# One stacked matmul per score bank in an attention kernel with relative positions

## The diff under test

`qa`, `qb` and `kk` are replaced by one stack `qs` for the queries and one stack `ks` for the keys, of 128 rows each: 48 rows of q (leading part, leading part, remainder; in `ks` the k rows beside them are leading part, remainder, leading part), the maximum in row 48, eight rows of height terms (four leading, four remainders) in rows 49 to 56, and the 64 rows of width terms (leading and remainder). A key chunk of 128 keys covers only four image rows, so only four of the 32 height terms are needed at a time: after the two score matmuls of a unit, SyncE overwrites rows 49 to 56 of that head with those of the next chunk, from DRAM (`next_h`, 28 in each group). The q, k and relative parts are first stored to DRAM (`save_qk`, `save_w`, `save_h`) and the stacks filled from there. The maxima are computed from a separate pair of stacks, `qm` and `km`, of 80 rows. SyncE's program now goes unit by unit: it waits for the scores of the unit, issues the rewrite, and then one piece of the filling.

```diff
-MAXROW = 32
-RELROW = (64, 96)
-
-N_AK = 6
-N_B = 4
+QROWS = 3 * HD
+MAXROW = QROWS
+HROW, KH = MAXROW + 1, P // W
+WROW = 64
+M_W, M_H, M_ROWS = HD, HD + W, HD + W + H
+
+N_M, N_S = 4, 9
+N_QK = 6
...
+PLACE_AT = [[min(next(u for u in range(UNITS) if ("turn", j) in sum(BODY[s][u], [])) + 1, UNITS - 1)
+             for j in range(HPG - 1)] for s in range(GPR)]
...
-        qa = [sb(f"qa{p}", [P, HPG, T], F32R) for p in range(2)]
-        qb = [sb(f"qb{p}", [P, HPG, T], F32R) for p in range(2)]
-        kk = [sb(f"kk{p}", [P, HPG, T], F32R) for p in range(2)]
+        d_q = nc.dram_tensor("d_q", [QROWS, HPG, T], F32, kind="Internal").ap()
+        d_k = nc.dram_tensor("d_k", [QROWS, HPG, T], F32, kind="Internal").ap()
+        d_w = nc.dram_tensor("d_w", [2, W, HPG, T], F32, kind="Internal").ap()
+        d_h = nc.dram_tensor("d_h", [2, CHUNKS, 2, KH, HPG, T], F32, kind="Internal").ap()
+
+        qs = [sb(f"qs{p}", [P, HPG, T], F32R) for p in range(2)]
+        ks = [sb(f"ks{p}", [P, HPG, T], F32R) for p in range(2)]
+        qm, km = sb("qm", [P, HPG, T], F32R), sb("km", [P, HPG, T], F32R)
...
-            def fill_stacks(p, done):
-
-                def head(j):
-                    for dst, src in ((qa[p][0:HD, j, :], qk_a[j:GC:HPG, :]), (qa[p][HD:2 * HD, j, :], qk_a[j:GC:HPG, :]),
-                                     (kk[p][0:HD, j, :], qk_a[GC + j:P:HPG, :]),
-                                     (kk[p][HD:2 * HD, j, :], qk_b[GC + j:P:HPG, :]),
-                                     (qa[p][RELROW[0]:RELROW[0] + 32, j, :], rel_a[0][j:P:HPG, :]),
-                                     (qa[p][RELROW[1]:RELROW[1] + 32, j, :], rel_a[1][j:P:HPG, :])):
-                        sp.dma_start(dst.bitcast(F32), src).then_inc(ak_placed[j], 16)
-
-                sp.wait_ge(qkb_ready, done + 1)
-                for j in range(HPG):
-                    head(j)
-                q = slice(0, GC)
-                rel = [slice(r, r + 32) for r in RELROW]
-                for dst, src in ((qb[p][0:HD], qk_b[q, :]), (qb[p][HD:2 * HD], qk_b[q, :]),
-                                 (qb[p][rel[0]], rel_b[0][:]), (qb[p][rel[1]], rel_b[1][:])):
-                    sp.dma_start(dst.bitcast(F32), src).then_inc(b_placed, 16)
+            def place_m(j, half):
+
+                if half == 0:
+                    sp.dma_start(qm[0:HD, j, :].bitcast(F32), qk_a[j:GC:HPG, :]).then_inc(m_placed[j], 16)
+                    sp.dma_start(km[0:HD, j, :].bitcast(F32), qk_a[GC + j:P:HPG, :]).then_inc(m_placed[j], 16)
+                else:
+                    sp.dma_start(qm[M_W:M_W + W, j, :].bitcast(F32), rel_a[0][j:P:HPG, :]).then_inc(m_placed[j], 16)
+                    sp.dma_start(qm[M_H:M_H + H, j, :].bitcast(F32), rel_a[1][j:P:HPG, :]).then_inc(m_placed[j], 16)
+
+            def save_qk(n):
+
+                q, k = slice(0, GC), slice(GC, P)
+                rows = slice(HD * n, HD * n + HD)
+                q_part, k_part = (qk_a, qk_a, qk_b)[n], (qk_a, qk_b, qk_a)[n]
+                sp.dma_start(d_q[rows].rearrange("c j t -> (c j) t"), q_part[q, :]).then_inc(qk_saved, 16)
+                sp.dma_start(d_k[rows].rearrange("c j t -> (c j) t"), k_part[k, :]).then_inc(qk_saved, 16)
+
+            def save_w(a):
+                sp.dma_start(d_w[a].rearrange("w j t -> (w j) t"), (rel_a, rel_b)[a][0][:]).then_inc(w_saved, 16)
+
+            def save_h(p, a):
+                sp.dma_start(d_h[p, :, a].rearrange("c h j t -> c (h j) t"), (rel_a, rel_b)[a][1][:]).then_inc(h_saved, 16)
+
+            def place_k(p, j, done):
+                sp.wait_ge(qk_saved, 16 * N_QK * (done + 1))
+                sp.dma_start(ks[p][0:QROWS, j:j + 2, :].bitcast(F32), d_k[:, j:j + 2]).then_inc(s_placed, 16)
+
+            def place_q(p, j):
+                sp.dma_start(qs[p][0:QROWS, j:j + 2, :].bitcast(F32), d_q[:, j:j + 2]).then_inc(s_placed, 16)
+
+            def place_w(p, j):
+                sp.dma_start(qs[p][WROW:P, j, :].bitcast(F32), d_w[:, :, j].rearrange("a w t -> (a w) t")).then_inc(s_placed, 16)
+
+            def place_h(p, done):
+
+                sp.wait_ge(h_saved, 16 * 2 * (done + 1))
+                sp.dma_start(qs[p][HROW:HROW + 2 * KH, :, :].bitcast(F32), d_h[p, 0].rearrange("a h j t -> (a h) j t")).then_inc(s_placed, 16)
+
+            def next_h(p, c, j):
+                sp.dma_start(qs[p][HROW:HROW + 2 * KH, j, :].bitcast(F32),
+                             d_h[p, c + 1, :, :, j].rearrange("a h t -> (a h) t")).then_inc(h_placed[j], 16)
 
             def place_max(j, p, turn_no, i):
                 read(sp, turn_no, i)
-                sp.dma_start(qb[p][MAXROW:MAXROW + 1, j, :].bitcast(F32), mrow[:, j, :]).then_inc(max_placed[j], 16)
+                sp.dma_start(qs[p][MAXROW:MAXROW + 1, j, :].bitcast(F32), mrow[:, j, :]).then_inc(max_placed[j], 16)
 
             def pack():
...
+                    place_m(0, 0)
+                    place_m(0, 1)
+                    for u in range(UNITS):
+                        c, j = u // HPG, u % HPG
+                        if c < CHUNKS - 1:
+
+                            sp.wait_ge(scores_ready, i * (GPR * UNITS * 2) + 2 * (s * UNITS + u) + 2)
+                            next_h(s % 2, c, j)
+                        if u < 2 * (HPG - 1):
+                            place_m(1 + u // 2, u % 2)
+                        if u == 6:
+                            sp.wait_ge(qkb_ready, group + 2)
+                        if u in (6, 7, 8):
+                            save_qk(u - 6)
+                        if u in (9, 10):
+                            save_w(u - 9)
+                        if u in (11, 12):
+                            save_h(p, u - 11)
+                        if u in (13, 15):
+                            place_k(p, u - 13, group + 1)
+                        if u in (14, 16):
+                            place_q(p, u - 14)
+                        if u == 17:
+                            sp.wait_ge(w_saved, 16 * 2 * (group + 2))
+                        if u in (17, 18, 19, 20):
+                            place_w(p, u - 17)
+                        if u == 21:
+                            place_h(p, group + 1)
+                        if u == 22 and s % GPI == 2:
+                            read(sp, BODY_NO[s, ("norm", 1)], i)
+                            pack()
...
+                        for turned in range(HPG - 1):
+                            if u == PLACE_AT[s][turned]:
+                                place_max(turned, p, BODY_NO[s, ("turn", turned)], i)
...
-            def scores_for_max(arg, p, group, no, i):
+            def scores_for_max(arg, group, no, i):
                 j, n = arg
                 if n == 0:
-                    pe.wait_ge(ak_placed[j], 16 * N_AK * (group + 1))
+                    pe.wait_ge(m_placed[j], 16 * N_M * (group + 1))
                 dst = bank_for(no, i)
-                nc.tensor.matmul(dst[:], qa[p][:, j, P * (n // 2):P * (n // 2) + P], kk[p][:, j, HALF * (n % 2):HALF * (n % 2) + HALF],
+                nc.tensor.matmul(dst[:], qm[0:M_ROWS, j, P * (n // 2):P * (n // 2) + P],
+                                 km[0:M_ROWS, j, HALF * (n % 2):HALF * (n % 2) + HALF],
...
-                    pe.wait_ge(b_placed, 16 * N_B * (group + 1))
+                    pe.wait_ge(s_placed, 16 * N_S * (group + 1))
                 if c == 0 and half == 0:
                     pe.wait_ge(max_placed[j], 16 * (group + 1))
+                if c and half == 0:
+                    pe.wait_ge(h_placed[j], (group * (CHUNKS - 1) + c) * 16)
                 exps(i * (2 * GPR * UNITS) + n + 1 - BANKS)
                 cols = slice(HALF * half, HALF * half + HALF)
-                for m, stack in enumerate((qa[p], qb[p])):
-                    last = nc.tensor.matmul(ps_s[n % BANKS][:], kk[p][:, j, P * c:P * c + P], stack[:, j, cols],
-                                            start=m == 0, stop=m == 1)
-                last.then_inc(scores_ready, 1)
+                nc.tensor.matmul(ps_s[n % BANKS][:], ks[p][:, j, P * c:P * c + P], qs[p][:, j, cols],
+                                 start=True, stop=True).then_inc(scores_ready, 1)
```

More of the change, by code:

```diff
@@ L188, in two_blocks @@
             "p (n m r) -> p n m r", n=2 * LAYERS, m=3)
-        onehot = att[:, 0, :]
+        onehot, onehot_m = att[:, 0, :], rel_b[1][:]
         ps_s = [psum(f"ps_s{n}", [P, HALF]) for n in range(BANKS)]
@@ L205, in two_blocks @@
         rest_ready, q2_ready, q3_ready, q_doubled = (sem(n) for n in ("rest_ready", "q2_ready", "q3_ready", "q_doubled"))
-        rel_a_ready, b_placed = sem("rel_a_ready"), sem("b_placed")
-        ak_placed = [sem(f"ak_placed{j}") for j in range(HPG)]
+        rel_a_ready = sem("rel_a_ready")
+        m_placed = [sem(f"m_placed{j}") for j in range(HPG)]
+        qk_saved, w_saved, h_saved, s_placed = (sem(n) for n in ("qk_saved", "w_saved", "h_saved", "s_placed"))
+        h_placed = [sem(f"h_placed{j}") for j in range(HPG)]
         max_ready = sem("max_ready")
```

(88 more changed lines are left out.)

## The program it belongs to

```python
def _gn(v, G=32, eps=1e-05):                       # group norm without weights, over H, W and 6 channels
    g = v.reshape(B_, H_, W_, G, C_ // G)
    m = jnp.mean(g, axis=(1, 2, 4), keepdims=True)
    s = jnp.var(g, axis=(1, 2, 4), keepdims=True)
    return ((g - m) / jnp.sqrt(s + eps)).reshape(v.shape)

# _L0_conv_ref, with B, H, W, DIM, NH = 8, 32, 32, 192, 12 and HD = 16; _L1_conv_ref computes the same
qkv = x @ qkv_w.T + qkv_b
qkv = qkv.reshape(b, h * w, 3, NH, HD).transpose(2, 0, 3, 1, 4).reshape(3, b * NH, h * w, HD)
q, k, v = (qkv[0], qkv[1], qkv[2])
attn = jnp.einsum('bqc,bkc->bqk', q * scale, k)
rel_h = jnp.einsum('bhwc,hkc->bhwk', r_q, Rh)
rel_w = jnp.einsum('bhwc,wkc->bhwk', r_q, Rw)
attn = (attn.reshape(b * NH, h, w, h, w) + rel_h[:, :, :, :, None] + rel_w[:, :, :, None, :]).reshape(b * NH, h * w, h * w)
attn = jax.nn.softmax(attn, axis=-1)
out = attn @ v
return out @ proj_w.T + proj_b

x = x + _L0_conv_ref(_gn(x), ...)
x = x + _L1_conv_ref(_gn(x), ...)
```

## Baseline

| what | value |
| --- | --- |
| time, median of 3 runs | 4287.64 us (4273.89 to 4289.26) |
| the profiled execution | 4277.18 us, its span 4275.4 us |
| TensorE (PE) busy | 4117.0 us, 96% of the span |
| VectorE (DVE) busy | 2786.4 us, 65% |
| ScalarE (ACT) busy | 2046.6 us, 48% |
| GpSimd (POOL) busy | 407.8 us, 10% |
| chain that ended last | PE 90%, DVE 5%, DMA 2% |
| mean granted TensorE clock | 0.965 of full |
| transfers on the main queue | 226.43 MB, 26.8% of the 16 DMA engines' span |

### Profiler output for the unedited kernel

One profiled execution on the slowest core, in us unless ns is written; L12 is line 12 of the kernel. 1 busy time (PEld: TensorE's weight loads), 2 busy tenths in 40 slices (PEclk: granted clock), 3 DMA queues, 4 the chain that ended last, 5 costly groups with the idle time before them and its releaser, 6 DMA issues.

```text
span 4275.4 us, 81554 instructions
## 1 busy us (share of the span) xinstructions
PE 4117.0 (96%) x27603; PEld 2510.2 (59%) x27603; DVE 2786.4 (65%) x4762; ACT 2046.6 (48%) x3423; POOL 407.8 (10%) x192
## 2 busy tenths in 40 slices
PE   3999999999999999999999999999999999999998
PEld 1555655656656665656555666565656556656665
DVE  4766666666657666676666667666666666667665
ACT  0245454554545445454544555455454444545444
POOL 3010001000100010010000100010010001000100
PEclk6799999999999999999999999999999999999999
DMA  3212332133223322322232223212422232223222
GB/s 92 53 36 44 78 51 54 36 72 62 39 59 62 61 42 51 76 41 53 57 59 53 41 65 66 54 36 59 74 39 54 46 67 56 39 68 61 53 42 46
DMA packets 134189, 234.72 MB, mean 55 GB/s; under 512 B 45700, under 2 KB 86684, under 8 KB 133724
## 3 DMA queue, kind: packets, MB, share of 16 engines
q1 hardware_dynamic: 114320, 226.43, 26.8%
q10 hardware_dynamic: 19404, 2.41, 0.5%
HBM read 23.95 MB, written 14.14 MB: 9 GB/s over the span
## 4 chain that ended last, share of the span: by engine, by line
PE 90%; DVE 5%; DMA 2%; issue 1%; ACT 1%; SPq 0%; POOL 0%; ACTq 0%; DVEq 0%; POOLq 0%
PE ps_s L855 32%; PE ps_m L831 19%; PE ps_u L866 18%; PE ps_m L823 9%; PE ps_m L789 4%; DVE mx L608 3%; PE ps_m L885 2%; PE ps_m L798 2%; DMA rsum<-rec_b 1%; PE ps_m L838 1%; PE ps_m L871 1%; DVE rel_b L603 1%; PE ps_m L754 1%; ACT rel_a L459 1%; PE ps_m L778 1%
## 5 line engine op out<-in xcount | busy, mean ns | idle before, releaser
L498 ACT ACTIVATE probs<-ps_s 128x512 f32<-128x512 f32 x3072 | 1793.1, 598 | 1611.8 <-PE ps_s L855 1035.4
L608 DVE TENSOR_REDUCE mx<-ps_m 128x1 f32<-128x512 f32 x3136 | 2043.8, 685 | 312.9 <-PE ps_m L831 300.8
L831 PE MATMUL ps_m<-kk,qa 128*128 128x512 f32 x3136 | 1350.2, 444 | 26.0 <-DVE rel_b L603 19.9
L855 PE MATMUL ps_s<-qa,kk 128*128 128x512 f32 x3072 | 1281.5, 417 | 19.0 <-issue 18.8
L855 PE MATMUL ps_s<-qb,kk 128*128 128x512 f32 x3072 | 1225.3, 399 | 0.0
L831 PEld LDWEIGHTS ps_m<-kk,qa 128*128 128x128 f32 x3136 | 593.2, 193 | 692.5 <-issue 434.4
L866 PE MATMUL ps_u<-probs,vv 128*32 128x512 f32 x6176 | 839.3, 616 | 26.7 <-DVE att L704 26.2
L855 PEld LDWEIGHTS ps_s<-qa,kk 128*128 128x128 f32 x3072 | 589.4, 192 | 211.6 <-issue 84.8
L855 PEld LDWEIGHTS ps_s<-qb,kk 128*128 128x128 f32 x3072 | 589.5, 192 | 108.8
L603 DVE TENSOR_TENSOR rel_b<-ps_m,rel_a 128x512 fp32r<-128x512 f32 x200 | 183.2, 917 | 519.5 <-ACT rel_a L459 519.5
L823 PE MATMUL ps_m<-qx,tab 128*128 128x32 bf16 x9600 | 426.9, 205 | 31.5 <-POOL qx L416 31.2
(11 more groups left out here) (85 smaller groups left out, 1229.3 us busy)
## 6 DMA issues: line engine op xcount, KB each, us to landing
qa<-rel_a SPq DMA_DIRECT2D x392, 128.0 KB, 3.1
qb<-rel_b SPq DMA_DIRECT2D x98, 512.0 KB, 12.7
qa<-qk_a SPq DMA_DIRECT2D x392, 64.0 KB, 2.6
qb<-qk_b SPq DMA_DIRECT2D x98, 256.0 KB, 6.7
out_x<-xtok SPq DMA_DIRECT2D x17, 768.0 KB, 3.9
kk<-qk_a SPq DMA_DIRECT2D x196, 64.0 KB, 2.5
kk<-qk_b SPq DMA_DIRECT2D x196, 64.0 KB, 2.6
xtok<-out_x SPq DMA_DIRECT2D x9, 768.0 KB, 4.9
```

What stands on the lines that cost most here:

```text
L498: nc.scalar.activation(probs[:, unit % RING, HALF * step:HALF * step + HALF], ps_s[n % BANKS][:], ACT.Exp).then_inc(exp_done, 1)
L608: nc.vector.tensor_reduce(mx[:, j, n // 2, n % 2:n % 2 + 1], bank[no % BANKS][:], AX.X, ALU.max).then_inc(free[no % BANKS], 1)
L831: nc.tensor.matmul(dst[:], qa[p][:, j, P * (n // 2):P * (n // 2) + P], kk[p][:, j, HALF * (n % 2):HALF * (n % 2) + HALF], start=True, stop ...
L855: last = nc.tensor.matmul(ps_s[n % BANKS][:], kk[p][:, j, P * c:P * c + P], stack[:, j, cols], start=m == 0, stop=m == 1)
```

## Forecast, written ahead of the run

The prediction took TensorE to bound the kernel wherever the change acts. A floor of 3050 us, 130 us for the coupling of engines and 100 us for late rewrites summed to 3280 us, range 3110 to 3600 us.

## Timing with the edit

The edit saved 1.3% of the run time.

The changed kernel takes 4232.93 us, median of 4 runs (4224.35 to 4241.72), against 4288.45 us for the kernel before beside it. The ratio is 0.9874, interval 0.9837 to 0.9910: 1.3% faster, 54 us. The forecast was 3280 us, with a range of 3110 to 3600 us.

The account below looks back on a forecast made before the run.

Parts of the forecast that it names:

- the floor: Whole kernel: 2892 us of work left on TensorE plus the 158 us it idles now, 3050 us, not expected to be reached.
- the coupling of the engines: TensorE, VectorE and ScalarE, coupled by three banks, pace different stretches of a group; 130 us put on this.
- late rewrites: Around units 6 to 12, height-row rewrites come late by a few us in some groups: 100 us in all.
- The removed matmul: Each score bank loses its matmul on qb: 3072 times 399 ns, 1225.3 us of busy TensorE time, all on the path.
- TensorE bounds the kernel wherever the change acts: Busy 4117.0 of 4275.4 us; its 11.1 us windows are full whether VectorE is at 9.54 or 7.25 us.
- The picture of who sets the pace: VectorE where maxima are dense, TensorE where relative terms are computed, ScalarE only in a group's first units, without maxima.
- keep their 512 columns and so their time: The maxima's matmuls on TensorE were claimed to take the same time after the change, having the same 512 columns.
- The traffic: Per group it grows from 3.6 to about 8.7 MB; 65 us at 134 GB/s, though stores to DRAM should go faster.
- The strongest way to the other side: Saturated queue: each rewrite lands 10 us after its scores, eight chunks give 90 us a group, 4350 us; slower, chance 0.07.

## Afterwards

### Why the prediction was wrong

The forecast of 3280 us was a sum: 3050 us as the floor after one matmul for each score bank is gone (1225 us), 130 us for the coupling of the engines, 100 us for late rewrites. The changed kernel took 4232.93 us, beside 4288.45 before.

**Main cause.** The removed matmul was worth 291 us, not 1225, and keeping the height rows up to date cost about 206 us of that again. With one matmul for each bank in the otherwise unchanged kernel the time was 3978.56 us against 4269.13; with the whole change but without the rewrites it was 4011.86 against the same 4269.13, a ratio of 0.9393; the whole change ran at 0.9874 of the time before. Another 49 us went to the maxima's matmuls over 80 rows instead of 128, with which the granted clock was lower. The direction of the forecast was right, but only by what these costs left of the 291 us.

The way from before to after in measured ratios, each turned into us of 4288:

| step | ratio | us |
| --- | --- | --- |
| one matmul instead of two, nothing else | 0.9318 | -292 |
| also the new stacks, their stores and fills, with maxima still over 128 rows, no rewrites | 0.9279 | -17 |
| maxima over 80 rows | 0.9393 | +49 |
| rewrites, with the stores of the relative terms cut to an eighth | 0.9528 | +58 |
| the stores in full | 0.9874 | +148 |

**The removed matmul, taken as 3072 times 399 ns or 1225 us, all on the path: the step that failed.** 399 ns is how long one such matmul lasts, and the next starts while it is under way. From start to next start there are 0.254 us, or 780 us in all (0.231 us in the median, which would be 710). The page gave a hint: the busy times of TensorE's groups add up to far more than the engine's 4117.0 us, so they overlap, and none of them can be subtracted from it. From that same step came the floor of 3050 us; with 780 us it would have been about 3500 us, and the sum about 3725 us, still above the range. So this step does not stand alone: the coupling, below, was too small as well.

**TensorE bounds the kernel wherever the change acts.** Nearly right for the kernel before: with the reductions of the maxima cut from 0.69 to 0.29 us it gained 32 us only (one run). But it was nearly a draw. In units 18 to 23 of a group VectorE was busy for 12.6 of 14.7 us. The windows that showed TensorE full with VectorE at 9.54 of 11.1 us were read as room for TensorE to shrink; they said how little it could. With one matmul, units 18 to 23 took 13.7 us, and 11.9 once the reductions were short.

**Coupling with VectorE and ScalarE, put at 130 us: mis-sized.** Of the 780 us, 490 came to nothing. 212 of them are VectorE's reductions (the matmul is worth 502 us with short reductions, 291 with full ones). The other 278 were missing even so. In that kernel TensorE's waits for the relative terms' remainder grew by 53 us and those for the filling of `qa` by 46 us, and how these and the rest share the 278 us is open. The picture of who sets the pace was half right: VectorE does where maxima are dense, but ScalarE does not in the first four units, where it was busy for 4.5 of 8.0 us with one matmul.

**The maxima's matmuls "keep their 512 columns and so their time": missed.** They went from 128 rows to 80. In the kernel without rewrites, with 80 rows the program took 4011.86 us at a mean granted clock of 0.919; with 128 rows, 48 of them zeros, 3963.68 us at 0.954. The sum had no term for the clock at all: from before to after it fell from 0.965 to 0.898.

**Late rewrites, put at 100 us, around units 6 to 12: right mechanism, about half the size.** They cost 206 us with what follows them, 3.9 of 4.8 us a group in units 15 to 17 (11.5 us, 7.6 without rewrites). The burst of stores was the main reason, as foreseen: with the four stores of the relative terms cut from 512 to 64 KB each the kernel took 4068.24 us, 0.9528 of the time before, where 0.9874 was measured with them in full. The 12.7 us used as the time of a transfer behind a burst was that of a 512 KB transfer; a rewrite of 32 KB travelled 6.4 to 8.6 us there. Not foreseen were two things. The stores of the height terms land after 7.3 and 9.9 us, those of the width terms of equal size after 3.6 and 4.0, and only behind the former do rewrites travel that long. And TensorE can come out of the wait at the lower clock: a wait of 3.04 us was followed by 5 us of matmuls at about twice their length. Units 15 to 17 were at half clock for 3.7 us a group in the mean, and not at all in the kernel without rewrites.

**The traffic, feared at 65 us a group at 134 GB/s: far too high.** The main queue moved 482.99 MB instead of 226.43 and its share of the engines' span went from 26.8 to 42.2%, at 360 GB/s while the width stores ran. Volume cost nothing that could be found: the kernel with all stores and fills but without rewrites, and with 128 rows in the maxima, was 17 us faster than the one with one matmul and the old filling. That one waits for `qa` before the first maxima of a group (45.7 us in all), and the new order issues that fill early; its gain lies in the same units, 4 to 14.

**The strongest way to the other side, a saturated queue with rewrites 10 us late all along.** It happened to five of the 28 rewrites of a group, those issued in units 12 to 16 (8.2 to 10.4 us from scores to landing in the median), not to all, and TensorE stood only before the first two. So the kernel did not get slower.

### What to carry to other kernels

Take as the price of a matmul the distance from its start to the next start, and check whether the groups' busy times add up to more than the engine's; if so, none of them may be subtracted. Before taking work from the busiest engine, look at the second busiest in the same stretch: where VectorE is busy for 12.6 of 14.7 us, at most 14% can be had while its work stays, and 7% came (14.7 to 13.7 us). A small transfer that the busiest engine will wait for should not be issued behind large ones that run on few DMA engines: behind stores with 16 engines the rewrites travelled 3 us, behind stores with 8 they travelled 6 to 9.

### What the runs showed of the hardware

- Two kernels that differ in the rows of the maxima's matmuls alone (80, or 128 with 48 rows of zeros, the same columns and count) had a mean granted clock of 0.919 and 0.954, and took 4011.86 and 3963.68 us. Fewer rows made the program slower. The difference in time lies in units 24 to 31, which hold 17 of a group's 65 such matmuls; in units 4 to 23, with the other 48, both kernels ran at the full clock. What in the activity brings the clock down, these runs do not say.
- Between these two kernels 283 us more at half clock went with 48 us more time. Had TensorE been the limit throughout, it would have been half of the 283 us. That others were the limit for part of it fits, but was not tested.
- Two stores of 512 KB from 128 partitions to DRAM took 3.6 and 7.3 us from the start of their issue to landing. The slower one has a slowest dimension of 8 and increments its semaphore 9 times, the faster 16 times. While only the slower ones ran, 8 packets were under way at a time, and 15 with the faster ones.
- During a wait of TensorE of 3.04 us in a busy stretch the granted clock fell to half (at 2061.19 us), and it rose again at 2068.02 us, 5 us after the wait.
